# A decoder layer with routed experts: the stretch between cross-attention and the experts put in another order

**Profiler page.** The page is one execution under the profiler, slowest core; times in us unless marked ns, Lnnn a source line. Parts: engine busy times, 40 slices in busy tenths (PEclk is TensorE's granted clock), DMA queues, the critical chain, the costliest instruction groups (busy, mean ns, idle before and its releaser), DMA issues.

```text
span 302.1 us, 7383 instructions
## 1 busy us (share of the span) xinstructions
PE 259.5 (86%) x2786; PEld 183.8 (61%) x2786; DVE 182.2 (60%) x481; ACT 123.3 (41%) x271; POOL 129.4 (43%) x188
## 2 busy tenths in 40 slices
PE   3799998977999999978965988999999999983930
PEld 3554477865888878867432575666666566553720
DVE  1699358656889999955374331555544777750690
ACT  2412259676564777754251204333333333300031
POOL 8900003581002148753477000555555555552690
PEclk9999999999999999996995899999999999998695
DMA  7999998800000012395122034445544443103951
GB/s 221 334 342 348 346 193 121 208 1 2 4 4 2 2 38 91 83 370 162 37 89 105 17 89 101 123 134 143 149 124 124 135 139 106 44 2 127 350 168 53
DMA packets 37410, 39.56 MB, mean 131 GB/s; under 512 B 5075, under 2 KB 35199, under 8 KB 37376
## 3 DMA queue, kind: packets, MB, share of 16 engines
q1 hardware_dynamic: 33536, 30.66, 37.4%
q0 software_dynamic: 3840, 8.43, 7.8%
HBM read 27.49 MB, written 13.68 MB: 136 GB/s over the span
## 4 chain that ended last, share of the span: by engine, by line
PE 41%; DVE 8%; issue 3%; DMA 2%; ACT 2%; POOL 1%; POOLq 0%; SPq 0%; DVEq 0%
PE psum L801 15%; PE psum L819 6%; PE psum L733 5%; PE psum L783 4%; PE psum L753 2%; PE psum L849 2%; PE psum L811 2%; DMA big<-routed_rows 1%; DVE res L1167 1%; PE psum L614 1%; PE psum L588 1%; DMA routed_rows<-region_w,dest 1%; PE psum L605 1%; DVE stats L1173 1%; PE psum L694 1%
## 5 line engine op out<-in xcount | busy, mean ns | idle before, releaser
L1468 POOL DMA_INDIRECT routed_rows<-region_w,dest x48 | 47.5, 990 | 60.2 <-DVE region_w L1136 52.9
L801 PE MATMUL psum<-big,region_o 128*64 x192 | 46.6, 385 | 0.6 <-ACT region_o L1327 0.6
L1435 POOL DMA_INDIRECT sorted_rows<-region_v,row_i x32 | 31.8, 992 | 10.2 <-issue 7.4
L1327 ACT ACTIVATE region_o<-psum,nw 128x256 f32<-128x256 f32 x48 | 20.0, 471 | 34.5 <-PE psum L783 34.5
L1124 DVE TENSOR_TENSOR region_w<-psum,region_w 128x256 f32<-128x256 f32 x24 | 10.2, 425 | 39.1 <-ACT region_w L1332 39.1
L801 PEld LDWEIGHTS psum<-big,region_o 128*64 128x64 f32 x192 | 24.3, 136 | 15.0 <-issue 4.6
L803 PE MATMUL psum<-big,region_o 128*64 128x256 f32 x128 | 31.0, 385 | 0.0
L819 PE MATMUL psum<-big,region_o 128*64 x96 | 24.9, 382 | 1.1 <-DVE region_o L1127 1.0
L1181 ACT ACTIVATE region_w<-psum 128x512 f32<-128x512 f32 x35 | 19.2, 594 | 16.1 <-PE psum L694 13.3
L1030 DVE TENSOR_REDUCE negmax<-psum 128x16 f32<-128x1024 f32 x16 | 19.6, 1222 | 8.6 <-PE psum L684 8.5
L1213 ACT ACTIVATE res<-res,shift,scales 128x256 f32<-128x256 f32 x24 | 13.7, 594 | 24.8 <-DVE shift L954 24.8
(11 more groups left out here) (210 smaller groups left out, 590.8 us busy)
## 6 DMA issues: line engine op xcount, KB each, us to landing
big<-in_L_ffn_w_dram SPq DMA_DIRECT2D x3, 2560.0 KB, 20.1
region_q<-sorted_rows SPq DMA_DIRECT2D x64, 64.5 KB
big<-routed_rows SPq DMA_DIRECT2D x8, 512.0 KB, 7.2
big<-in_L_ffn_w_dram SPq DMA_DIRECT2D x3, 768.0 KB
sorted_rows<-fill SPq DMA_DIRECT2D x1, 2064.0 KB, 29.6
region_q<-sorted_rows SPq DMA_DIRECT2D x16, 129.0 KB
big<-in_L_ffn_w_dram SPq DMA_DIRECT2D x3, 512.0 KB
res<-in_x_dram SPq DMA_DIRECT2D x2, 512.0 KB, 4.7
```

Source lines behind the costliest of these rows:

```text
L801: mm(gu[0:HT, n * GU:(n + 1) * GU], xT_b[:, c, n * P:n * P + HT], big[:, c * GU:][:, bass.ds(at[n], GU)], start=(c == 0), stop=(c == KC - ...
L1327: ins = a.activation(xe_T[b % 2][:, c, :], bank[b % 2][:, c * 2 * P:(c + 1) * 2 * P], ACT.Copy, scale=nw[:, c:c + 1])
L1435: g.indirect_dma_start(sorted_rows[:, :], bass.IndirectOffsetOnAxis(ap=row_i[:, t, k:k + 1], axis=0), send[:, t, k, :], None).then_inc(sor ...
L1468: g.indirect_dma_start(routed_rows[:, :], bass.IndirectOffsetOnAxis(ap=dest[:, slot, n:n + 1], axis=0), y_e[slot][:, n, :], None, bounds_c ...
```

**Starting point.**

| quantity | value |
|---|---|
| time, median of 2 runs | 301.64 us (301.49 to 301.8) |
| profiled execution | 303.85 us, span 302.1 us |
| busy: TensorE, VectorE, ScalarE, GpSimd | 259.5, 182.2, 123.3, 129.4 us |
| granted TensorE clock, whole span | 0.948 |
| granted clock, 150 to 155 / 155 to 160 / 160 to 165 / 165 to 170 / 170 to 175 us | 1.00 / 0.81 / 0.50 / 0.66 / 1.00 |
| second late output projection (`y` 6) ends on TensorE | 142.76 us |
| first row transposes of the experts begin on TensorE | 181.56 us |

**Reference program.**

```python
def _L0_attn_ref(x, Wq, Wk, Wv, Wo):                     # linear attention
    q, k, v = (einsum('bsd,ed->bse', x, W) for W in (Wq, Wk, Wv))
    return (q * cumsum(k * v, axis=-2) * sqrt(256) / 64) @ Wo.T
def _L0_xattn_ref(x, ctx, pos, ctx_pos, Wq, Wkv, Wout, bout):
    q = rope(x @ Wq, pos); k, v = split(ctx @ Wkv); k = rope(k, ctx_pos)   # 32 heads of 8
    w = softmax(einsum('bqhd,bkhd->bhqk', q, k) / sqrt(8), axis=-1)
    return einsum('bhqk,bkhd->bqhd', w, v).reshape(b, n, 256) @ Wout + bout
def _L0_ffn_ref(x, norm_w, router_w, w1, w2, sg, su, sd):
    flat = rmsnorm(x) * norm_w                            # 1024 x 256
    topk_w, topk_ids = top_k(softmax(flat @ router_w.T), 4)   # of 32 experts
    topk_w = topk_w / sum(topk_w)
    # the 4096 rows sorted by expert; ys[r] = (silu(g) * u) @ w2[e], g, u = split(xs[r] @ w1[e])
    routed = sum over the 4 choices of topk_w * ys
    shared = (silu(flat @ sg) * (flat @ su)) @ sd
    return x + routed + shared
x = layernorm(x + _L0_attn_ref(x, ...))                   # x is (16, 64, 256) float32
x = layernorm(x + _L0_xattn_ref(x, ctx_1024, ...))        # ctx is (16, 64, 128)
x = layernorm(x + _L0_ffn_ref(x, ...))
```

**Patch.** It orders the stretch from attention's last step to the first expert block anew on all engines and gives its results other banks. The turned probabilities of the last step get a home of their own, and the last four turnings other banks. Of the late weights the six experts that came in one part come in three, and the two last wait for another result. The first piece's norm and its sum of choices go from VectorE to GpSimd, and the products of the shared expert stand elsewhere in VectorE's order.

```diff
@@ -298,6 +299,7 @@
         VE_BY_DVE = 4
+        turned_home = lambda u: probs_T[u % 2] if u < KC * (B - 1) else probs[(B - 2) % 2][:, 512 * (u % 2):512 * (u % 2) + 512]
         STEPS = B + PV_LAG
@@ -328,42 +330,39 @@
         for u in range(KC * (B - 1), KC * B):
-            group(("T", u), "A", 4 + u % 2)
+            group(("T", u), "A", 2 + u % 2)
         group(("inv", 6), "V", 6)
+        group(("rank", 3), "A", 5)
+        group(("hT", 4), "A", 1)
         group(("O", 7), "A", 0)
-        group(("rank", 3), "A", 5)
-        group(("hT", 4), "A", 3)
-        group(("inv", 7), "V", 2)
-        group(("r", 4), "A", 4)
-        group(("y", 5), "V", 7)
-        group(("y", 6), "V", 6)
+        group(("r", 4), "A", 7)
+        group(("y", 5), None, 4)
+        group(("inv", 7), None, 5)
+        group(("rank", 4), "A", 3)
+        group(("y", 6), None, 6)
         group(("g", 0), None, 0)
-        group(("rank", 4), "A", 5)
-        group(("u", 0), None, 1)
-        group(("hT", 5), "A", 3)
-        group(("g", 1), None, 2)
-        group(("r", 5), "A", 4)
+        group(("u", 0), None, 2)
+        group(("hT", 5), "A", 1)
         group(("hT", 6), "A", 3)
-        group(("u", 1), None, 7)
-        group(("r", 6), "A", 4)
-        group(("rank", 5), "A", 5)
-        group(("g", 2), None, 6)
-        group(("rank", 6), "A", 5)
-        group(("total", 0), None, 4)
-        group(("u", 2), None, 1)
-        group(("g", 3), None, 0)
-        group(("u", 3), None, 3)
+        group(("g", 1), None, 4)
+        group(("r", 5), "A", 5)
+        group(("r", 6), "A", 7)
+        group(("u", 1), None, 6)
+        group(("rank", 5), "A", 1)
+        group(("g", 2), None, 3)
+        group(("rank", 6), None, 5)
+        group(("total", 0), None, 7)
+        group(("g", 3), None, 1)
+        group(("u", 2), None, 0)
+        group(("u", 3), None, 2)
+        group(("sd", 0), None, 4)
         group(("tables", 0), None, 5)
-        group(("sd", 0), None, 2)
-        group(("sd", 1), None, 7)
-        group(("sd", 2), None, 6)
-        group(("sd", 3), None, 4)
-        DRAINS["V"] = [key for key in DRAINS["V"] if key not in (("inv", 6), ("inv", 7), ("y", 5), ("y", 6))]
-        DRAINS["V"] += [("inv", 6), ("inv", 7), ("y", 5), ("y", 6), ("total", 0), ("u", 0), ("u", 1), ("tables", 0), ("u", 2), ("u", 3)]
+        group(("sd", 1), None, 6)
+        group(("sd", 2), None, 7)
+        group(("sd", 3), None, 3)
+        DRAINS["V"] += [("inv", 7), ("y", 5), ("y", 6), ("u", 0), ("u", 1), ("total", 0), ("u", 2), ("u", 3), ("tables", 0)]
         DRAINS["V"] += [("sd", i) for i in range(PR)]
-        last_read = [("T", KC * (B - 1)), ("T", KC * B - 1), ("O", 7), ("rank", 3), ("hT", 4), ("r", 4), ("rank", 4), ("hT", 5),
-                     ("r", 5), ("hT", 6), ("r", 6), ("rank", 5), ("rank", 6)]
-        DRAINS["A"] = [key for key in DRAINS["A"] if key not in last_read] + last_read + [("g", n) for n in range(4)]
+        DRAINS["A"] += [("g", 0), ("rank", 6), ("g", 1), ("g", 2), ("g", 3)]
         FULL = {key: i + 1 for i, key in enumerate(GROUPS)}
@@ -436,9 +435,11 @@
             load_experts(KEPT, FREED, ld_late)
-            sp.wait_ge(bank_full, FULL[("S", B - 1)])
-            load_experts(EARLY, KEPT, ld_late)
-            sp.wait_ge(bank_full, FULL[("inv", TT - 1)])
+            parts = (("S", B - 1), ("T", KC * B - 1), ("O", TT - 1))
+            for n, key in enumerate(parts):
+                sp.wait_ge(bank_full, FULL[key])
+                load_experts(EARLY + (KEPT - EARLY) * n // len(parts), EARLY + (KEPT - EARLY) * (n + 1) // len(parts), ld_late)
+            sp.wait_ge(bank_full, FULL[("u", 0)])
             load_experts(FREED, E, ld_late)
@@ -665,12 +666,12 @@
                             mm(ps(("O", tile))[32 * k:32 * k + 32, at:at + S], vbd_m[:, u * BLK + k, l, :],
-                               probs_T[u % 2][:, k * P + l * S:k * P + (l + 1) * S], start=(u % 4 == 0 and l == 0), stop=False,
+                               turned_home(u)[:, k * P + l * S:k * P + (l + 1) * S], start=(u % 4 == 0 and l == 0), stop=False,
                                tile_position=(0, 32 * k))
...
                             ins = mm(ps(("O", tile))[32 * k:32 * k + 32, KC * P:KC * P + S], head_row[:, l, u % 4, :],
-                                     probs_T[u % 2][:, k * P + l * S:k * P + (l + 1) * S], start=False,
+                                     turned_home(u)[:, k * P + l * S:k * P + (l + 1) * S], start=False,
                                      stop=(u % 4 == 3 and l == 1), tile_position=(0, 32 * k))
@@ -713,15 +714,16 @@
                     turned_probs(s - T_LAG)
-            values(B - 2)
             turned_probs(B - 1)
             spread_inverse(6)
-            values(B - 1)
+            values(B - 2)
             ranked(3)
             turned(4)
-            spread_inverse(7)
+            values(B - 1)
             scored(4)
             projected(5)
+            spread_inverse(7)
+            ranked(4)
             projected(6)
@@ -753,22 +755,20 @@
                 complete(ins, ("sd", i))
-            shared_up(0, ("g",))
-            ranked(4)
-            shared_up(0, ("u",))
-            turned(5)
+            shared_up(0)
+            turned(5), turned(6)
             shared_up(1, ("g",))
-            scored(5)
-            turned(6)
+            scored(5), scored(6)
             shared_up(1, ("u",))
-            scored(6)
             ranked(5)
...
             tile_counts()
-            shared_up(2, ("u",)), shared_up(3)
+            shared_up(3, ("g",))
+            shared_up(2, ("u",)), shared_up(3, ("u",))
+            shared_down(0)
             tables()
-            for i in range(PR):
+            for i in range(1, PR):
                 shared_down(i)
@@ -823,7 +823,7 @@
             pe.wait_ge(ld_early, 16 * (KC + 1))
-            pe.wait_ge(ld_late, 3 * 16 * (KC + 1))
+            pe.wait_ge(ld_late, 5 * 16 * (KC + 1))
             for key in (("tables", 0), ("u", 3), ("sd", 3)):
@@ -982,8 +982,9 @@
                 dve.wait_ge(bank_full, SEND_FREE[i])
-                for t in PIECES[i]:
-                    normalise(t, send[:, t, 0, 0:D], gain).then_inc(h_ready, 1)
+                if i > 0:
+                    for t in PIECES[i]:
+                        normalise(t, send[:, t, 0, 0:D], gain).then_inc(h_ready, 1)
                 shift_of(tiles_of_piece(i), x2_shift)
@@ -997,8 +998,12 @@
                                 ALU.subtract).then_inc(topv_ready, 1)
-                link(v.tensor_tensor(onehot[:, tiles], expert_id[:, :].unsqueeze(1).unsqueeze(1).to_broadcast([P, n, TOP, E]),
-                                     top_i[:, tiles, 0:TOP].unsqueeze(3).to_broadcast([P, n, TOP, E]), ALU.is_equal))
+                ins = v.tensor_tensor(onehot[:, tiles], expert_id[:, :].unsqueeze(1).unsqueeze(1).to_broadcast([P, n, TOP, E]),
+                                      top_i[:, tiles, 0:TOP].unsqueeze(3).to_broadcast([P, n, TOP, E]), ALU.is_equal)
+                if i == 0:
+                    ins.then_inc(onehot_ready, 1)
+                    return
+                link(ins)
                 with nc.allow_low_precision("zeros and ones"):
@@ -1048,18 +1053,16 @@
             norm_h(4)
+            sum_weights(3), place_rows(3)
             inverse(7)
-            sum_weights(3), place_rows(3)
+            route(4)
             divided(7)
-            route(4)
             add_y(5)
...
             add_y(6)
-            norm_h(5)
-            norm_h(6)
-            route(5)
+            norm_h(5), norm_h(6)
+            route(5), route(6)
             sum_weights(5), place_rows(5)
-            route(6)
             sum_weights(6), place_rows(6)
@@ -1067,6 +1070,7 @@
                 drained(ins, ("u", n), "V")
+            shared_mul(0), shared_mul(1)
@@ -1096,7 +1100,7 @@
             ins.then_inc(table_ready, 1)
-            shared_mul(0), shared_mul(1)
+            shared_mul(2), shared_mul(3)
             wait_full(dve, ("tables", 0))
@@ -1109,7 +1113,6 @@
             drained(ins, ("tables", 0), "V")
-            shared_mul(2), shared_mul(3)
             dve.wait_ge(x2_ready, TT)
@@ -1269,7 +1272,7 @@
                 for u in range(KC * b, KC * b + KC):
-                    copy_out(("T", u), probs_T[u % 2], ps(("T", u))[:, :])
+                    copy_out(("T", u), turned_home(u), ps(("T", u))[:, :])
             for s in range(B):
@@ -1279,7 +1282,7 @@
                     ranks_out(i)
-                if s >= T_LAG:
+                if T_LAG <= s < B - 1:
                     probs_out(s - T_LAG)
@@ -1295,29 +1298,27 @@
                 drained(a.activation(silu_s[n % 2], ps(("g", n))[:, :], ACT.Silu), ("g", n), "A")
-            probs_out(B - 1)
+            probs_out(B - 2), probs_out(B - 1)
             weigh(3)
-            o_out(7)
+            copies(4)
             ranks_out(3)
             h_out(4)
-            copies(4)
+            o_out(7)
             logits_out(4)
```

(35 more changed lines are left out.)

**Forecast.** TensorE's order was taken to set the end: 8.9 us for the large hole and slow clock plus 3 us for the earlier addition, about 12 us, about 11 us left after scatters and row loads; 290.5 us, range 286.5 to 296 us.

**Outcome.** Run time went down by 4.5%.

The changed kernel takes 288.15 us (median of 2 runs, 287.74 to 288.57) where the kernel before took 301.64 us. The ratio is 0.9553, 95% interval 0.949 to 0.9616: 13.5 us, or 4.5%, faster. The profiled execution took 287.74 us with a span of 286.0 us.

A forecast was written before the change was run, and what follows sets the result against it.

The forecast's parts named there:

- The large hole: TensorE idle ahead of `u` 2, because VectorE multiplies `u` 0 after the tables: 5.7 us, 8.9 us with the slow clock, removed.
- The slow clock as a cost of its own: TensorE's matmul groups behind the hole run at half clock, costing 1.9 + 1.3 = 3.2 us besides the idle time.
- The term of 3 us: VectorE adds `y` 6 without first waiting 3.32 us for rank 4; last tile's norm, routing and ranks follow: 3 us counted.
- The scatters and row loads: GpSimd's last scatter ends near 162 us, experts begin near 170 instead of 181.56 us; leaves about 11 of 12 us.
- The early steps on GpSimd: Two early steps given to GpSimd; nothing counted for them.

**Why the prediction was right, and what it missed.**

**The main cause: two idle holes of TensorE ahead of the experts, each followed by half clock.** The first, 1.55 us at 135 us, came from loading six experts' weights in one part. The second, 5.74 us at 156 us, came from VectorE multiplying the shared expert's halves (`g` and `u`) only behind the chain of small steps that makes the tables of the expert blocks. Four moves close both: the last eight experts' weights in four parts of two, the products first, two other results of TensorE ahead of the one whose bank had to be waited for, and one of the shared expert's last products (`sd`) ahead of the tables. With these four alone the kernel before took 291.99 us beside 303.84 us: 11.85 us, where the whole change has 13.6 us by its ratio of 0.9553.

**The large hole: the right mechanism, and near in size.** The prediction put it at 5.7 us of idle and 3.2 us of slow clock, 8.9 us. From the count of rows per expert to the experts' first row transposes the changed kernel takes 16.17 us in place of 25.15 us, 9.0 us less in the two profiled executions. By the times it is less. With the products put back behind the tables, and TensorE's order around them with it, the changed kernel took 295.66 us, a ratio of 0.9756 to the kernel before in place of 0.9553: 6.2 us, with an idle time of 5.91 us. The clock recovered one group of matmuls sooner there. With the weights in parts the kernel before took 298.99 us, and with all four moves 291.99 us: 7.0 us, or 7.9 us by the ratios of 0.9871 and 0.9610.

**The slow clock as a cost of its own: right.** With 44 transposes in the hole whose results nobody reads the kernel before took 300.25 us beside 303.83 us (ratio 0.9911, 0.9867 to 0.9955), and the two groups of matmuls behind them 1.98 and 1.88 us in place of 3.78 and 3.20 us; the granted clock (the share of full speed that TensorE gets, 2.4 GHz at 1.00 and 1.2 GHz at 0.50) stayed at 1.00. The Trainium skill, "TensorE: Matmul & The Clock Gate", Part 1, says that the array's clock is gated down by default and released by activity; this run agrees, as work without any use held the granted clock at 1.00.

**The term of 3 us: its cause failed, and it was too small.** The prediction credited the second gain to VectorE, which waited 3.32 us for the ranks of one piece of rows before it added attention's last output projection. The stretch from the last attention scores to the end of that projection became 4.0 us shorter, the one from there to the row counts 2.6 us, 6.5 us together before rounding. With the late weights in four parts and nothing else changed, they are 3.4 and 0.9 us shorter, and the kernel took 298.99 us beside 303.83 us (ratio 0.9871, 0.9791 to 0.9952). So about two thirds of it belong to a load that the prediction never priced. The wait itself fell from 3.32 to 1.07 us in that run, though VectorE's order was as before: most of it came with the small hole of TensorE and the half clock behind it. The other way round, the changed kernel with these weights in one part again had a ratio of 0.9742 to the kernel before in place of 0.9553, 5.7 us more: TensorE stood idle for 2.45 us and then ran at half clock until 146 us. The step that failed was the reading of the trace ahead of the large hole: an idle time of 1.55 us with no releaser, and projections at half clock (3.76 us for eight matmuls that take 1.97 us at full clock), stood in the same timeline. The earlier addition and the rest of the new order in these two stretches are left with about 2.2 us (6.5 less 4.3); neither was tried alone.

**The scatters and row loads: right in kind.** The prediction let the last scatter end near 162 us and the experts begin near 170 us, with 1 us lost. The scatter ended at 158.43 us and the experts began at 165.27 us. The chain of waits of the changed kernel now leads over them, as these pieces of it show (start, length, what):

```profile
157.47 2.44 DMA sorted_rows<-region_v,row_i
...
163.37 3.16 DMA region_q<-sorted_rows
...
166.57 0.66 PE psum L783 x4
```

TensorE waits 0.70 us for the second block's rows. By this chain, less work ahead of the experts would now bring little unless the scatters end earlier too.

**The early steps on GpSimd, counted as nothing:** from the first scores' maximum to the last one it is 60.56 us before and 60.01 us after, 0.55 us less. They were not tried alone.

**The sum came nearer than its terms.** It was 290.5 us against 288.15 us, 2.35 us too high. The weights that it left out have about 4 to 5 us, and against them stand a large hole priced at 8.9 us that has 6 to 8 us by the times, and an earlier addition priced at 3 us that has 2.2 us at most. That these errors offset each other is luck.

**What to carry to other kernels.**

Read every stretch ahead of the large wait for its granted clock, not only the stretch behind it: here a group of matmuls at twice its usual duration marked a hole of 1.55 us that cost 4 to 5 us of time. Ask for a large load in parts when an engine with a long straight program is running, even if nobody waits for the load. Where a result's bank waits for a slow reader, first issue the results whose banks are free.

**What the runs showed of the hardware.**

- **A load can stop an engine that does not wait for it.** With six experts' weights (2.3 MB) in one part the transfer engines were full or nearly so from 130 to 136 us (a share of 0.86 or more in every 2 us), and TensorE stood still for 1.55, 2.45, 1.73 and 1.55 us in the four kernels that load them so, once in the middle of a run of matmuls with no wait among them. In the four kernels that load them in parts it never stood so, though with the four moves the transfer engines were as full for 4 us (1.07 and 1.10 from 136 to 140 us). In the three kernels that have one part and TensorE's old order the hole lies between the same two matmuls of one rank computation, at 135.2, 134.8 and 135.4 us.
- **What the load holds up is not shown.** A transfer of an instruction queue (0.02 MB) stands next to the hole. It began between 134.0 and 134.5 us in all four kernels with the weights in one part, and between 130.5 and 133.0 us in the four with them in parts. This points to instructions that came late; that this is the way, no run here shows. The Trainium skill, "Runtime: NRT & Kernel Launch", section "Instruction fetch mechanics", says that a sequencer fetches its next block of instructions over a DMA queue of its own while it runs the current one, at a cost that is mostly hidden. If that transfer is such a fetch for TensorE, its cost was not hidden under this load: 1.55 to 2.45 us of idle time.
- **A short hole can cost more than its length.** With the large hole cut to 2.79 us (the products ahead of the tables, alone) the clock still fell to 0.50 (two groups at 3.78 and 2.78 us), and 1.55 us was enough at 135 us in the kernel before: the clock read 0.91 from 136 to 138 us and 0.50 behind that. The hole of 1.05 us behind the 44 transposes and, in the kernel with four moves, holes of 0.2 to 0.9 us left it at 1.00.
- **The length of a slow stretch varies.** Two groups of matmuls that take 1.88 us each at full clock took 3.78 and 3.20 us behind the hole of 5.74 us in the kernel before, 3.78 and 2.47 us behind one of 5.89 us with the weights in parts, and 3.75 and 1.89 us behind one of 5.91 us in the changed kernel with its products put back. Runs of the kernel before on one chip went from 302.68 us at a granted clock of 0.958 to 305.55 us at 0.948; those of the kernel with four moves only from 291.12 to 292.57 us.
